# A fused attention and wide-convolution kernel: the value phase cut into half turns, with outputs one tile behind

## The chip, the cores and the metric

The kernel runs on one core of a Trainium2 chip. The metric is the device time of one execution in microseconds (us). Engines are called by the names of the profile: PE (TensorE matmul) and PEld (its weight loads), DVE (VectorE), ACT (ScalarE), POOL (GpSimd) and SP (SyncE, which here issues nearly all transfers).

## The reference, cut to what matters

The input is `x[8, 192, 128, 128]` in float32. Two layers follow each other:

```
h   = groupnorm(x)                                  # 32 groups of 6 channels
qkv = depthwise3x3(w_qkv @ h)                       # 576 channels
q,k = l2norm over the pixels;  attn = softmax(q k^T * temperature)   # 4 heads of 48
x1  = x + w_proj @ (attn @ v)
out = x1 + wide_row_convolution(groupnorm(x1)) + bias
```

The kernel multiplies attention and projection into one 192x192 matrix per image (`m16`), so that the output of an image is `v @ m + x`.

## The kernel before, in words

The program first takes layer 0 image by image (8 images), then layer 1 in a second block. The change touches layer 0 alone. Float32 values are held as pairs of f16, a high half that ACT copies out of PSUM and a low half (value minus high) that DVE makes.

**Units.** An image has 32 quads of four rows. The pointwise product makes a quad in five blocks of channels: three for q and k (t = 0, 1, 2) and two for v (t = 3 with 128 channels and t = 4 with 64). One quad of one block is a unit: PE runs `pointwise` (five matmuls of 512 columns, L782), ACT `y_high` (L639), DVE `y_low` (L1094), and SP stores it to DRAM from `ystage` (L397). `ystage` has one buffer for each block t, so `y_high` of a quad waits until the store of the quad before of the same block has landed (`y_stored[t]`).

**Tiles.** The 3x3 convolution works on 22 tiles of six rows. A tile is loaded from DRAM across partitions (`load_tile` for q and k, 1560 KB; `load_values` for v, 780 KB, into one of two buffers) and multiplied with band matrices (`taps`, L792: 36 matmuls of 96 columns for a bank of four channel groups).

**Phases.** Each image has a q phase, in which PE runs the taps of q and k and a gram matrix (L810) with pointwise units of the q and k blocks between them, a short attention step, and a value phase. Both go in 11 turns of two tiles. The last two turns are "late" ones: `MAIN` = 9 turns are regular, and turns 9 and 10 hold units that belong to the next work (in the q phase the v blocks of quads 0 to 4; in the value phase the q and k blocks of quads 0 to 4 of the next image, which are normalised there as well, after its statistics are summed: `stats_sums`, `stats_final`, `stats_columns`). `EARLY` = 5 is how many quads are ahead of the tiles. In the value phase of all images but the last, SP also loads rows of the next image (`load` into `stage`) and DVE takes their statistics (`stats_load`, two operations, L1038 and L1039).

**A value tile.** Three banks of taps; each is copied to `vrow` by `value_high` (ACT, L661) and `value_low` (DVE, L1113), and gives back one of two accumulators only after `value_low`. Then come three pairs of rows: `transpose_pair` (PE, six transposes into a single bank, L838), `copy_transposed` (DVE, L1117, which frees that bank), `output_pair` (PE, ten matmuls with `m16` and six that add x, L851 and L855), `z_pair` (ACT, two copies of the bank: f16 to `z_out`, L670, and f32 to `zf`, L673), `z_low` (DVE, `zf` minus the high half, L1123), and `add_pair` (POOL, sums of `zf` and its square, L583, L584, L586). `store_z` (SP, L422) writes the tile; the next tile's `z_pair` waits until it has landed.

**Order on PE in a regular value turn**, before: taps of tile 0 (all three); P, T0, P, T1 with P a pointwise unit and T a transposed pair; tap group, T2, tap group, output 0, tap group of tile 1, output 1; P, output 2, T0, P, T1, P, P... and at the end, for tile 1, T2, the last unit and outputs 0, 1, 2 in a row. The other engines have their lists in the same order, each written by hand; waits are on counting semaphores.

**Transfers.** SP issues in program order and waits in program order: the load of tile 1 of the next turn (`load_values(b, it + 1, 1, ...)`) is the last but one thing in its list for a turn, behind all stores of the turn, and the load of tile 0 is the first of the next turn.

Of the kernel before, what the change touches and what calls it, by code (L numbers as in the profile page):

```python
# [7 lines left out]
GROUPS, GC = 32, 6  # L8
# [33 lines left out]
EARLY = 5  # L42
# [16 lines left out]
def conv_kernel(nc, x, w_qk, w_dw, masks_in, select_in, w_proj_t, temperature, wide_w, wide_t, bias,  # L59
# [7 lines left out]
    with ctx:  # L67
# [186 lines left out]
        def q_slot(it, i, late):  # L254
            if late:
                return [(n, t, Q_SET[(n * NV + t) % 3]) for n in early(it, i) for t in range(NQ, NB)]
            return [(it * PER + EARLY + i, t, Q_SET[t]) for t in range(NQ)]

        def v_slot(it, i, late):
            if late:  # L260
                return [(n, t, V_SET[t]) for n in early(it, i) for t in range(NQ)]
            return [(it * PER + EARLY + i, t, V_SET[(i * NV + t) % 3]) for t in range(NQ, NB)]

# [8 lines left out]
        def halves(engine, body):  # L272
            with engine.Fori(0, MAIN // 2) as j:
                body((j, 0))
                body((j, 1))
# [42 lines left out]
        def _(sp):  # L318
# [107 lines left out]
            def rows_for(it, s):  # L426

                return LOADS if isinstance(it, int) and it == MAIN else it * PER + EARLY + 2 * s

            def q_refill(b, u, i, late, ahead):  # L430

                it = turn(u)
                if not late and not (isinstance(it, int) and it == MAIN - 1):
                    after_norm(b, quad(u, EARLY + 1 + i)[0])
                    load(b, quad(u, EARLY + 3 + i), 3)
                elif not late and i < 2 and ahead:
                    after_norm(b, quad(u, EARLY + 1 + i)[0])
                    load(b + 1, quad((0, 0), i), 2)
# [5 lines left out]
            def v_refill(b, u, i, late):  # L444
                it = turn(u)
                if late:
                    n = (it - MAIN) * PER + i
                    after_norm(b + 1, n)
                    load(b + 1, quad((0, 0), n + 2), 3)
                else:  # L450
                    after_stats(b + 1, quad(u, EARLY + i)[0])
                    if isinstance(it, int) and it == MAIN - 1 and i > 0:
                        load(b + 1, quad((0, 0), i - 1), 3)
                    else:
                        load(b + 1, quad(u, EARLY + 2 + i), 2)

            def q_turn(b, u, late, ahead):
# [12 lines left out]
                if final:  # L470
                    load_values(b, 0, 1, 4)
                else:
                    load_tile(b, it + 1, 1, rows_for(it, 1))
                store_y(b, q_slot(it, 2, late))
                q_refill(b, u, 2, late, ahead)

            def v_turn(b, u, late, ahead):
                it = turn(u)
                final = late and it == ITERS - 1
                work = not late or ahead  # L480
                owner = b + 1 if late else b
                if not final:
                    load_values(b, it + 1, 0, rows_for(it, 0))
                if work:
                    store_y(owner, v_slot(it, 0, late))
                if ahead:
                    v_refill(b, u, 0, late)
                if work:
                    store_y(owner, v_slot(it, 1, late)[0:1])
                store_z(b, it, 0, PAIRS_T)  # L490
                if final and ahead:
                    sp.wait_ge(v_full, 2 * BANKS_V + (b + 1) * TILES * BANKS_V)
                    settled(sp)
                    load_tile(b + 1, 0, 0, 2)
                if work:
                    store_y(owner, v_slot(it, 1, late)[1:])
                if ahead:
                    v_refill(b, u, 1, late)
                if work:
# [1056 lines left out]
```

## Time and profile before

| | |
|---|---|
| median of 3 runs | 6817.98 us (6809.89 to 6823.52) |
| the profiled execution, its own time | 6799.46 us |
| its span, first to last instruction | 6797.8 us |
| mean granted TensorE clock | 0.953 |
| PE busy, share of the span | 5864.5 us, 86% |
| DVE, ACT, POOL | 58%, 44%, 27% |

The statistics of the first image end at about 103 us. The first attention matrix is done at 569.6 us and the last one at 5747.8 us, so an image takes (5747.8 - 569.6) / 7 = 739.7 us: some 375 us of q phase and attention and some 365 us of value phase. Layer 1 takes the last 745 us. Times below are from the start of the span.

### The profile page before, as it was taken

Reading aid. Unit: us, or ns where it says so; the run is one execution under the profiler, and the core shown is the slowest. Engines: PE = TensorE matmul, PEld = TensorE weight load, DVE = VectorE, ACT = ScalarE, POOL = GpSimd, SP = SyncE. Lnnn points to the kernel's source line nnn. Section 1 sums busy time; section 2 is a strip of 40 time slices with the busy share of each in tenths; the row PEclk is TensorE's granted clock in tenths of the full one; section 3 lists DMA queues with packets and bytes.
Section 4 is the critical chain, followed back from the end, with each engine's and each line's share of the span. In section 5 each row is a group of like instructions: output and inputs, shape, how many; then the busy total and the mean of one; then the engine's idle time right before and its main releaser. Section 6 shows DMA issues by size and latency. Waiting matters only on the chain. (4 is left out here: it accounts for less than half of the span.)

```text
span 6797.8 us, 225471 instructions
## 1 busy us (share of the span) xinstructions
PE 5864.5 (86%) x87058; PEld 4889.2 (72%) x87058; DVE 3961.9 (58%) x7448; ACT 2975.6 (44%) x6260; POOL 1844.8 (27%) x1682
## 2 busy tenths in 40 slices
PE   1898889887998899888998799888988899977777
PEld 0786668766886678766876688667876687767777
DVE  6555566456655665556555665566656664555565
ACT  0443344333443344334433344334433443447777
POOL 7003620164004510362005500451026200641111
PEclk9998999999998999999999899999999999989998
DMA  6884578655974589566865588458945785559998
GB/s 149 209 219 139 160 186 222 162 158 164 224 202 134 159 210 222 142 175 174 223 159 172 157 222 211 138 154 207 228 141 164 187 226 139 145 167 299 303 296 269
DMA packets 1067135, 1293.70 MB, mean 190 GB/s; under 512 B 109616, under 2 KB 875776, under 8 KB 1036032
## 3 DMA queue, kind: packets, MB, share of 16 engines
q1 hardware_dynamic: 1041152, 1187.92, 65.1%
q0 software_dynamic: 25600, 100.67, 5.1%
q8 instruction: 241, 3.95, 0.2%
q14 instruction: 142, 1.16, 0.1%
HBM read 774.16 MB, written 514.22 MB: 190 GB/s over the span
## 5 line engine op out<-in xcount | busy, mean ns | idle before, releaser
L792 PE MATMUL bank<-bands,space 128*128 128x96 f16 x57024 | 2641.4, 210 | 218.8 <-DMA space<-yv_scratch 133.0
L792 PEld LDWEIGHTS bank<-bands,space 128*128 128x128 f16 x57024 | 2571.9, 100 | 279.4 <-issue 183.7
L1094 DVE TENSOR_TENSOR space<-bank,space 128x512 f16<-128x512 f32 (+1 forms) x1280 | 882.3, 689 | 715.8 <-ACT space L639 714.1
L639 ACT ACTIVATE space<-bank 128x512 f16<-128x512 f32 (+1 forms) x1280 | 766.9, 599 | 930.6 <-PE bank L782 593.3
L1108 DVE TENSOR_TENSOR rows_sp<-bank,rows_sp 128x384 f16<-128x384 f32 x1056 | 578.7, 557 | 877.6 <-ACT rows_sp L654 874.7
L654 ACT ACTIVATE rows_sp<-bank 128x384 f16<-128x384 f32 x1056 | 514.1, 491 | 1167.7 <-PE bank L792 1165.5
L782 PE MATMUL bank<-xa_hi,w 128*128 (+2 forms) x2560 | 781.2, 387 | 115.6 <-DVE xb L1087 79.4
L592 POOL MEMSET space<- 128x384 f32 x8 | 3.3, 418 | 3009.3 <-DVE m L1175 3009.3
L583 POOL TENSOR_TENSOR sq<-space 128x384 f32<-128x384 f32 x512 | 497.3, 971 | 1168.4 <-ACT space L673 1120.2
L782 PE MATMUL bank<-xb,w 128*128 (+2 forms) x2560 | 773.7, 384 | 0.6 <-issue 0.6
L1469 ACT ACTIVATE mixed_out<-bank,shift,t_sd 128x128 f32<-128x128 f32 x1536 | 555.2, 476 | 174.4 <-PE bank L1451 103.0
L661 ACT ACTIVATE rows_sp<-bank 128x384 f16<-128x384 f32 x528 | 258.4, 491 | 837.2 <-PE bank L792 469.0
L851 PE MATMUL bank<-m,rows_sp 128*128 128x192 f16 x5120 | 580.2, 247 | 41.4 <-ACT space L673 40.8
L1502 DVE SCALAR_TENSOR_TENSOR mixed_out<-bank,t_s,mixed_out 128x128 f32<-128x128 f32 x1536 | 432.7, 344 | 281.8 <-ACT mixed_out L1469 278.1
L586 POOL TENSOR_TENSOR space<-space,sq 128x384 f32<-128x384 f32 x512 | 575.5, 1124 | 40.2
L1123 DVE TENSOR_TENSOR space<-space 128x384 f16<-128x384 f32 x512 | 432.0, 855 | 218.9 <-ACT space L673 217.9
L584 POOL TENSOR_TENSOR space<-space 128x384 f32<-128x384 f32 x512 | 552.2, 1079 | 0.0
L1447 PE MATMUL bank<-wide,zin 128*128 128x128 f16 x1536 | 375.1, 244 | 154.1 <-DVE mixed_out L1502 127.6
L782 PE MATMUL bank<-xa_lo,w 128*128 (+3 forms) x1280 | 491.5, 384 | 0.0
L782 PEld LDWEIGHTS bank<-xb,w 128*128 128x128 f16 (+1 forms) x2560 | 259.3, 101 | 304.8 <-issue 15.6
L1113 DVE TENSOR_TENSOR rows_sp<-bank,rows_sp 128x384 f16<-128x384 f32 x528 | 292.2, 556 | 312.0 <-ACT rows_sp L661 304.4
L851 PEld LDWEIGHTS bank<-m,rows_sp 128*128 128x128 f16 x5120 | 392.5, 98 | 105.9 <-issue 41.4
(149 smaller groups left out, 8092.6 us busy)
## 6 DMA issues: line engine op xcount, KB each, us to landing
space<-y_scratch SPq DMA_DIRECT2D x176, 1560.0 KB, 8.1
y_scratch<-space SPq DMA_DIRECT2D x768, 260.0 KB
space<-yv_scratch SPq DMA_DIRECT2D x176, 780.0 KB, 6.2
stage<-in_x SPq DMA_DIRECT2D x480, 256.0 KB, 3.9
zin<-z_scratch SPq DMA_DIRECT2D x64, 1536.0 KB, 8.0
out<-mixed_out POOLq DMA_DIRECT2D x64, 1536.0 KB, 8.9
z_scratch<-space SPq DMA_DIRECT2D x168, 576.0 KB, 4.9
stage<-in_x SPq DMA_DIRECT2D x736, 128.0 KB, 4.9
```

The costliest lines, as they stand in the source:

```text
L583: nc.gpsimd.tensor_tensor(sq[:, :], zf[:, slot, :], zf[:, slot, :], ALU.mult).then_inc(pool_step, 1)
L584: nc.gpsimd.tensor_tensor(sum_z, sum_z, zf[:, slot, :], ALU.add).then_inc(pool_step, 1)
L586: nc.gpsimd.tensor_tensor(sum_q, sum_q, sq[:, :], ALU.add).then_inc(z_summed, 1)
L639: nc.scalar.activation(ystage[0:m, t, :, 0, 1:1 + W], rows(bank[0:m, :]), ACT.Copy).then_inc(y_hi, 1)
L654: nc.scalar.activation(tile_out(q, 0), tile_in(s, q), ACT.Copy).then_inc(qk_hi, 1)
L782: last = nc.tensor.matmul(bank[0:c1 - c0, :], w1[:, low, wblk, c0:c1], win[blk], start=k == 0, stop=k == len(PRODUCTS) - 1, skip_group_che ...
L792: last = nc.tensor.matmul(bank[:, i * BAND:(i + 1) * BAND], tile[:, g_in + i, y_low, dx:dx + W], bands[:, w_low, g_band + i, dx, :], start ...
L851: nc.tensor.matmul(out_ps, vt[:, r, blk * P:(blk + 1) * P], m16[:, low, wblk, :], start=n == 0, stop=False, skip_group_check=True)
L1094: nc.vector.tensor_tensor(ystage[0:m, t, :, 1, 1:1 + W], rows(bank[0:m, :]), ystage[0:m, t, :, 0, 1:1 + W], ALU.subtract).then_inc(y_split, 1)
L1108: nc.vector.tensor_tensor(tile_out(q, 1), tile_in(s, q), tile_out(q, 0), ALU.subtract)\
L1469: last = nc.scalar.activation(mixed_out[:, s, c, :], psum[3 + q % 3][:, k * W:(k + 1) * W], ACT.Identity, scale=sd[:, c // GC:c // GC + 1] ...
L1502: last = nc.vector.scalar_tensor_tensor(mixed_out[:, s, c, :], psum[q % 3][:, k * W:(k + 1) * W], sc[:, c // GC:c // GC + 1], mixed_out[:, ...
```

## The change: half turns in the value phase

- **Half turns.** The value phase goes tile by tile (`v_tile`, `values`). On PE a tile is: tap group 0; T2 and output 0 of the tile before; tap group 1; output 1 of the tile before; tap group 2; output 2 of the tile before; then P, T0, P, T1, P. The outputs lag one tile. `pe`'s wait for an output bank now names `z_split` too.
- **z's lower half from PSUM.** `z_low` is two `scalar_tensor_tensor` instructions (192 elements each) that read the PSUM bank, scale it and subtract the high half, instead of one `tensor_tensor` on `zf`. `z_pair` makes its first copy without waiting for `z_split` and `z_summed`; only the second one waits for `z_summed`.
- **Transfers.** In a regular turn SP issues load, refill, `store_z` of the tile before, stores of three units for each half. The load for tile (it+1, s) comes at the head of half s.
- **Counts.** `EARLY` becomes `EARLY_Q` = 4, `EARLY_V` = 6 and `EARLY_S` = 5. Regular value turns hold 52 units of v (54 before), late ones 12 of q and k (15 before); the q phase holds 84 units of q and k and 12 of v (81 and 10 before); the program's prologue four quads in place of five. In the q phase `load_tile(b, it + 1, 1)` moves behind the turn's last stores and last refill.
- **Late turns.** In the first late half `stats_sums` follows output 0, two quads are normalised and there are no units; then three, three and six units.

```
-            def v_turn(b, it, late, first, ahead):          # PE
-                for q in range(AHEAD if first else 0, BANKS_V):
-                    value_taps(b, it, 0, q)
-                pointwise(owner, slots[0][0:1])
-                transpose_pair(b, it, 0, 0)
...
+            def v_tile(b, it, s, owner, units, first=False):
+                last_t, last_s = before(it, s)
+                for q in range(BANKS_V):
+                    if not (first and q < AHEAD):
+                        value_taps(b, it, s, q)
+                    if not first:
+                        if q == 0:
+                            transpose_pair(b, last_t, last_s, 2)
+                        output_pair(b, last_t, last_s, q)
+                for rp in range(2):
+                    pointwise(owner, units[rp:rp + 1])
+                    transpose_pair(b, it, s, rp)
+                pointwise(owner, units[2:3])
...
+            def v_main(b, u, ahead, first=False):           # SP
+                it = turn(u)
+                load_values(b, it + 1, 0, rows_for(it, 0))
+                if ahead:
+                    v_refill(b, u, 0)
+                if not first:
+                    store_z(b, *before(it, 0), PAIRS_T)
+                store_y(b, v_units(it, 0))
+                load_values(b, it + 1, 1, rows_for(it, 1))
+                if ahead:
+                    v_refill(b, u, 1)
+                store_z(b, *before(it, 1), PAIRS_T)
+                if ahead:
+                    v_refill(b, u, 2)
+                store_y(b, v_units(it, 1))
...
+            def v_tile(b, it, s, owner, units, quads, norms=(), first=False):   # DVE
+                last_t, last_s = before(it, s)
+                if not first:
+                    copy_transposed(b, last_t, last_s, 2)
+                value_low(b, it, s, 0)
+                if not first:
+                    z_low(b, last_t, last_s, 0)
+                for at in quads[0:1]:
+                    stats_load(b + 1, at)
+                value_low(b, it, s, 1)
+                if not first:
+                    z_low(b, last_t, last_s, 1)
+                for at in quads[1:]:
+                    stats_load(b + 1, at)
+                value_low(b, it, s, 2)
+                for at in norms:
+                    normalise_scale(owner, at)
+                if not first:
+                    z_low(b, last_t, last_s, 2)
+                for rp in range(2):
+                    copy_transposed(b, it, s, rp)
+                    y_low(owner, units[rp:rp + 1])
+                y_low(owner, units[2:3])
...
+            def values(b, it, s, first=False):              # ACT, then y_high of the half's units
+                for q in range(BANKS_V):
+                    value_high(b, it, s, q)
+                    if not first:
+                        z_pair(b, *before(it, s), q)
...
                 if not final:
                     load_tile(b, it + 1, 1, rows_for(it, 1))   # q phase, SP: now after store_y and q_refill of slot 2
...
-                nc.vector.tensor_tensor(lo, zf[:, rp, :].rearrange("p (r g c) -> p r g c", r=2, c=CG), hi, ALU.subtract)\
-                    .then_inc(z_split, 1)
+                for i in range(2):
+                    hi, lo = [z_out[:, :, 2 * rp + i, half, :] for half in range(2)]
+                    bank = z_bank(s, rp)[:, i * C:(i + 1) * C].rearrange("p (g c) -> p g c", c=CG)
+                    last = nc.vector.scalar_tensor_tensor(lo, bank, 1.0 / UP ** 2, hi, ALU.mult, ALU.subtract)
+                last.then_inc(z_split, 1)
```

## Rows read from the trace of the kernel before

**Rows 1.** Stretches: regular value turns, late ones, q phase; last image's regular turns.

```profile
core 0: us, PE busy (x) PEld busy (x) DVE busy (x) ACT busy (x) POOL busy (x), PEclk, DMA share, GB/s
1314.00:1593.00 279.00, 237.44 (x3340) 191.25 (x3341) 162.91 (x266) 102.42 (x213) 162.42 (x157) 0.96 0.56 158
1593.00:1680.00 87.00, 60.24 (x751) 47.88 (x747) 58.59 (x97) 36.00 (x69) 37.98 (x39) 0.88 0.63 167
1700.00:2010.00 310.00, 308.32 (x5104) 259.22 (x5103) 179.05 (x304) 146.53 (x274) 0.00 (x0) 1.00 0.88 219
5749.00:5995.00 246.00, 228.06 (x3291) 183.48 (x3291) 133.57 (x211) 100.01 (x207) 155.37 (x154) 0.98 0.49 139
```

**Rows 2.** Waits in eight regular turns (1340 to 1585 us): total us, times, longest.

```profile
ACT space L639 <- DMA yv_scratch<-space: 25.4, 13, 3.5
PE bank L792 <- DMA space<-yv_scratch: 19.8, 8, 4.2
```

**Rows 3.** PE in time, from one regular turn of the last image: start, length.

```profile
5910.48 0.59 PE L782 MATMUL bank<-xa_hi,w 128*128 x2
...
5911.56 0.50 PE L838 MATMUL bank<-ident,rows_sp 128*128 128x128 f16 x6
5911.99 0.62 PE L782 MATMUL bank<-xa_hi,w 128*64 x2
...
5913.19 0.59 PE L851 MATMUL bank<-m,rows_sp 128*128 128x192 f16 x5
...
5927.08 1.69 PE L792 MATMUL bank<-bands,space 128*128 128x96 f16 x36
5928.61 0.58 PE L851 MATMUL bank<-m,rows_sp 128*128 128x192 f16 x5
...
5929.72 1.69 PE L792 MATMUL bank<-bands,space 128*128 128x96 f16 x36
```

**Rows 4.** Groups by line, 1340 to 1585 us: busy, mean ns.

```profile
L1123 DVE TENSOR_TENSOR space<-space 128x384 f16<-128x384 f32 x48 | 38.7, 818 | 19.1 <-ACT space L673 19.1
L1094 DVE TENSOR_TENSOR space<-bank,space 128x512 f16<-128x512 f32 (+1 forms) x45 | 30.8, 685 | 31.3 <-ACT space L639 31.3
L1113 DVE TENSOR_TENSOR rows_sp<-bank,rows_sp 128x384 f16<-128x384 f32 x48 | 26.7, 556 | 26.9 <-ACT rows_sp L661 25.9
L1117 DVE COPY rows_sp<-bank 128x768 f16<-128x768 f16 x45 | 24.8, 550 | 24.5 <-PE bank L838 24.4
L1038 DVE BATCH_NORM_STATS2 stats<-stage 128x512 f32 (+1 forms) x24 | 16.3, 677 | 0.0
L639 ACT ACTIVATE space<-bank 128x512 f16<-128x512 f32 (+1 forms) x45 | 27.1, 603 | 51.4 <-PE bank L782 26.0 <-DMA yv_scratch<-space 25.4
L661 ACT ACTIVATE rows_sp<-bank 128x384 f16<-128x384 f32 x48 | 23.6, 491 | 83.6 <-PE bank L838 44.4 <-PE bank L792 39.2
```

**Rows 5.** The page's group of DVE's scalar_tensor_tensor on PSUM, in layer 1.

```profile
L1502 DVE SCALAR_TENSOR_TENSOR mixed_out<-bank,t_s,mixed_out 128x128 f32<-128x128 f32 x1536 | 432.7, 344 | 281.8 <-ACT mixed_out L1469 278.1
```

**Rows 6.** Issues, us to landing: 1399 to 1402, 1383 to 1387, 1600 to 1608, 1700 to 2010 us.

```profile
yv_scratch<-space SPq DMA_DIRECT2D x1, 260.0 KB, 2.9
...
yv_scratch<-space SPq DMA_DIRECT2D x1, 260.0 KB, 8.6
...
space<-yv_scratch SPq DMA_DIRECT2D x1, 780.0 KB, 4.3
...
space<-y_scratch SPq DMA_DIRECT2D x20, 1560.0 KB, 7.6
```

**Rows 7.** PE in time, the late value turns up to the next image.

```profile
1592.60 3.22 PE L792 MATMUL bank<-bands,space 128*128 128x96 f16 x72
...
1601.41 3.06 PE L792 MATMUL bank<-bands,space 128*128 128x96 f16 x36 [5.59 <-DVE rows_sp L1113]
...
1632.76 0.60 PE L782 MATMUL bank<-xa_hi,w 128*128 128x512 f16 x2 [2.85 <-DVE xb L1087]
...
1679.97 0.34 PE L819 MATMUL bank<-zeros 128*96 128x128 f16 x1 [4.93 <-issue]
```

More of the change, by code:

```diff
@@ L270, in turn, with halves @@
             return u[0] * 2 + u[1]
-        def halves(engine, body):
-            with engine.Fori(0, MAIN // 2) as j:
+        def halves(engine, body, first=0):
+            with engine.Fori(first, MAIN // 2) as j:
                 body((j, 0))
@@ L442, in q_refill, with v_refill @@
                         load(b + 1, quad((0, 0), n + 2), 2)
[L444 to L449, printed above, removed]
-                else:
[L451 to L455, printed above, removed]
+            def v_refill(b, u, i):
+                after_stats(b + 1, quad(u, EARLY_S + i)[0])
+                if isinstance(turn(u), int) and turn(u) == MAIN - 1 and i > 0:
+                    load(b + 1, quad((0, 0), i - 1), 3)
+                else:
+                    load(b + 1, quad(u, EARLY_S + 2 + i), 2)
             def q_turn(b, u, late, ahead):
@@ L686, in q_norm @@
             def q_norm(u, i, late):
-                it = turn(u)
-                none = late or (isinstance(it, int) and it == MAIN - 1 and i == PER - 1)
-                return None if none else quad(u, EARLY + 1 + i)
+                return None if late else quad(u, EARLY_Q + 1 + i)
             def q_turn(b, u, late, rooted):
@@ new lines, in values, with v_main, v_late @@
+            def values(b, it, s, first=False):
[3 more added lines that the diff above has]
+                        z_pair(b, *before(it, s), q)
+            def v_main(b, u, first=False):
+                it = turn(u)
+                for s in range(2):
+                    values(b, it, s, first and s == 0)
+                    y_high(b, v_units(it, s))
+            def v_late(b, it, ahead):
+                for s in range(2):
+                    if ahead and it == MAIN and s == 0:
+                        value_high(b, it, s, 0)
+                        z_pair(b, *before(it, s), 0)
+                        value_high(b, it, s, 1)
+                        root(b * 2 + 2, GROUPS + 2)
+                        z_pair(b, *before(it, s), 1)
+                        value_high(b, it, s, 2)
+                        z_pair(b, *before(it, s), 2)
+                        for n in ahead_quads(it, s):
+                            normalise_hi(b + 1, quad((0, 0), n))
+                        act.wait_ge(borders, 2 * (b + 2))
+                        settled(act)
+                    else:
+                        values(b, it, s)
+                        if ahead:
+                            units = ahead_units(it, s)
+                            step(b + 1, units[0:3], b + 1, quad((0, 0), ahead_quads(it, s)[0]))
+                            y_high(b + 1, units[3:4])
+                        if it == ITERS - 1 and s:
+                            z_pair(b, it, s, 0)
+                        if ahead:
+                            y_high(b + 1, units[4:])
@@ L1203, in q_norm @@
             def q_norm(u, i, late):
-                it = turn(u)
-                none = late or (isinstance(it, int) and it == MAIN - 1 and i == PER - 1)
-                return None if none else quad(u, EARLY + 1 + i)
+                return None if late else quad(u, EARLY_Q + 1 + i)
             def q_stats(b, u, i, late, ahead):
```

342 lines of the change are left out of this document (137 added, 205 removed).

## The prediction

> **What bounds the kernel now.** I read the table of stretches first. In the q phase PE is busy 308.3 of 310 us at a granted clock of 1.00: nothing but less PE work shortens it. In the regular value turns it is busy 237.4 of 279 us, in the late ones 60.2 of 87 us, each below full clock [rows 1]. So the value phase is where time can be had: 42 + 27 us an image, and no other engine is near full there (DVE 163 and POOL 162 of 279 us). The table also holds a natural experiment. The last image loads no rows of a next one and takes no statistics, and its nine regular turns take 246 us, 27.3 a turn, against 279 us, 31 a turn, before (over eight inner turns, 1340 to 1585 us, 30.6) [rows 1, 2].
>
> The waits say why. In eight inner turns PE's taps stand 19.8 us in eight stalls for the value load, one a turn [rows 2]: that load is the last but one in SP's list for a turn, behind the turn's stores, so it is issued just before its tile is due, and needs 4.3 us with the queue empty and more behind other transfers [rows 6]. A long stall is paid twice: 36 taps of the late turn took 3.06 us behind a stall of 5.59 us, 1.69 us at full clock [rows 3, 7]. That is a granted clock of 1.2 against 2.4 GHz.
>
> **PE's work in a half turn.** From starts in the last image: a tap group 5927.08 to 5928.61, 1.53; an output pair up to 5929.72, 1.11; a unit of 128 channels 1.08, one of 64 channels 1.20; a transposed pair 0.43 [rows 3]. A half is 3 x 1.53 + 3 x 1.11 + 3 x 1.14 + 3 x 0.43 = 12.6 us, 25.1 a turn. This is the floor: 5.5 us under 30.6.
>
> **What the new order does to each wait**, in us after tap group 0 of a half starts, PE at its floor. Tap groups start at 0, 3.1 and 5.7, the units and transposes at 8.4 to 12.6.
>
> *Value load.* It is issued when the third tap group is done, 7.5, for the half two later, that is 17 us ahead. Its 19.8 us per eight turns (2.5 a turn, and about 1 us of slow clock) go.
>
> *Value banks.* Taps end to T0: ACT 0.49 and DVE 0.56 [rows 4], 1.3 us with hand-offs, under output 2 and P (2.25 us). DVE's list before `value_low` 2 holds one `stats_load` (L1038 and L1039, 0.68 and 0.67) in the first half, two in the second: about 0.1 us of stall there in the undisturbed case.
>
> *z's lower half.* One 384-element operation at a mean of 0.818 [rows 4] becomes two of 192. The nearest rows are the same operation on PSUM with 128 elements at 0.344 [rows 5] and L1113 and L1094, 384 and 512 elements at 0.556 and 0.685 (1 ns an element) [rows 4]: 0.41 each, 0.82 in all. Bounds 0.69 (both at 0.344) and 1.11 (both at 0.556). I take 0.82: no change in DVE time; at 1.11 it would be 0.9 us more in a half that has some 2.5 us of DVE slack.
>
> *The store of the first unit.* This is what I expect to be late next. A half's units are blocks 3, 4, 3 or 4, 3, 4, so the third `y_high` waits until the first unit's store has landed, 3 us after on PE; `ystage` has one buffer per block. Behind that `y_high` stand, on ACT, `value_high` 0 of the next half, and behind its `y_low`, on DVE, `copy_transposed` 2 and `value_low` 0, which tap group 2 needs. T0 is done at 10.0, its copy (0.55) at 10.5, the first `y_low` (0.69) at 11.2; SP issues at 11.4. Landing was 2.9 us after issue with the queue nearly empty and 8.6 us behind two value loads and a z store [rows 6]. In the new list the store stands behind one value load (7.5), one 384 KB refill (8.2 to 9.3) and the z store (10.3). The value load lands at 7.5 + 4.3 = 11.8. What follows goes at an estimated 250 GB/s, the q phase's 219 GB/s over its share of 0.88 [rows 1]: 384 KB in 1.5, 576 KB in 2.3 and 260 KB in 1.0 us, so the unit lands at 16.6, 5.2 us after issue; if the three overlap their fixed part, nearer to 15.9. I take 16.3. Then 0.60 + 0.69 + 0.55 + 0.56 and hand-offs, 2.5 [rows 4]: `value_low` 0 is done at 18.8, where tap group 2 is due at 12.6 + 5.7 = 18.3. The second half has another refill of 1.1 us ahead of its stores: 19.9. So the halves last 18.8 - 5.7 = 13.1 and 14.2, a turn 27.3; I take 27.5, with 0.2 for the clock. Bounds: 25.1 (lands in 3 us) and 33.7 (8.6 us, below). The Trainium skill ("DMA: Bandwidth & Descriptors", Queues, rings and completion order) says that each of the 16 engines takes the descriptors of a ring in ring order. The trace agrees (2.9 against 8.6 us), and it speaks against this change: it moves the value load right in front of the stores.
>
> *Ends.* The first half has no outputs to do (3 x 1.11 + 0.43, 3.8 us, which move into the late part) and the last regular turn two units less (2.2 us). Nine turns: 9 x 27.5 - 6.0 = 241.5 against 279 [rows 1]: **-37.5 us an image**. Bounds -59 and +18.
>
> *Late turns.* 1592.60 to 1679.97, 87.4 us, 60.2 of them busy [rows 1, 7]. Work: three units fewer (-3.4), the lagging outputs (+3.8), some 2 us of slow clock gone: 59. Of the 27 us idle, 5.59 are `stats_columns` on DVE ahead of the last `z_low` and of `value_low`: now a tap group, T2 and an output cover 3 of them. The wait of 2.85 for a quad's normalisation [rows 7], seen twice, goes, since a quad is normalised one half ahead. The wait of 4.93 at the end stays. The new first late half has no units between its transposes, so each waits for its copy, and the last half has six units with two of each block and so the store wait. I put the idle time at 10: 69, **-18.4 us**, bounds 0 and -25. The gain is least sure here.
>
> *Q phase.* Three units of q and k and two of v come in, 5 x 1.1 = **+5.5 us** on a full engine [rows 1]. The tile load that moves behind the last stores is issued some 8 us later than now; its tile is due about 20 us after, and it lands in 7.6 [rows 6]: hidden. With that cover gone, rival 3.
>
> **Sum.** An image with a next one: -37.5 - 18.4 + 5.5 = -50.4; seven of them -353. Last image, no refills and no statistics: unit stores land in 4 us or so, 25.6 a turn, 9 x 25.6 - 6.0 = 224.4 against 246, and +5.5: -16. Prologue, three units less: -3. In all -372, of the profiled execution's 6799.5: 6427.5. The median of the runs shown is 6818.0, 18.5 above that execution, so 6446 for a median; I say 6445.
>
> **Rivals.**
> 1. *The store wait becomes the clock of the loop (slower).* If the first unit's store lands 8.6 us after issue, as behind two loads [rows 6], it is 20.0 + 2.5 = 22.5, and a half lasts 22.5 - 5.7 = 16.8, a turn 33.7. Image: +18 - 10 + 5.5 = +14; seven of them +95, with the last image and the prologue about +75: 6890. It decides from where an image is even, 18 halves x p - 6 + 69 + 5.5 = 279 + 87.4, p = 16.6, a landing 8.4 us after issue. For it: such a landing is in the trace. Against: it stood behind 780 KB more than the new list has.
> 2. *Half the gain.* DVE's list (three copies, three `value_low`, z, units and 1.5 statistics, about 9.9 us a half) and the store wait add rather than overlap: halves of 14.8, turns of 29.6, 9 x 29.6 - 6 = 260.4, -18.6 an image, the late turns -10: -23 x 7 - 10, about 6645.
> 3. *The q phase starts to wait.* The DMA share there is 0.88 [rows 1]. If the later tile load costs 3 us in each of 11 turns, +33 an image: -50 + 33 = -17, with the last image 6680.
> 4. *PE's floor is met.* Turns of 25.2, late turns -25: -58 - 25 + 5.5 = -78 an image: about 6260.
> 5. *No change.* It needs gains and losses to cancel; nothing speaks for it.
>
> **Chances.** Forecast (6350 to 6550) 0.55; half the gain 0.2; floor 0.1; q phase 0.05; slower 0.08; no change 0.02. From the floor's upper part to the half gain's: 6290 to 6650 holds 8 in 10. What a measurement can tell from no change is about 0.2%: faster 0.90, same 0.02, slower 0.08.
>
> **What would show it.** PE's waits for the value load at 0; regular turns of 27.5 us; ACT L639 waiting for `yv_scratch` stores about once in a half, 2 to 4 us each; DVE's z operation twice as often, 0.4 us each; the q phase still over 99% busy and 5.5 us longer; the late part at 69 us. Wrong would be: PE waiting on L1113 for several us in every half (rival 1 or 2), or PE idle for y tiles in the q phase (3).

## The result, and the profile after

The changed kernel takes 6580.15 us (median of 4 runs, 6563.59 to 6589.35) against 6813.93 us before (6800.33 to 6823.52) in the same session: ratio 0.9656, 95% interval 0.9629 to 0.9682, 234 us less. The prediction said 6445 us and 6290 to 6650: the direction and the range held, but a third of the forecast gain of 372 us is missing. The profiled execution has a span of 6580.9 us.

The stretches of the kernel after, as in [rows 1]: regular value turns of the second image, its late turns, the q phase, and the last image's regular turns.

```profile
1300.00:1544.00 244.00, 216.05 (x3194) 177.98 (x3191) 139.32 (x305) 92.50 (x203) 139.35 (x151) 0.99 0.61 176
1558.00:1614.00 56.00, 43.69 (x610) 35.51 (x610) 40.43 (x73) 28.27 (x56) 29.39 (x34) 0.94 0.68 169
1640.00:1970.00 330.00, 323.81 (x5333) 271.34 (x5331) 187.63 (x318) 151.93 (x284) 0.00 (x0) 0.99 0.88 215
5564.00:5791.00 227.00, 221.58 (x3382) 184.69 (x3380) 117.98 (x267) 98.68 (x212) 148.15 (x160) 1.00 0.53 154
```

PE's share in the regular turns rises from 0.85 to 0.885 (216.05 of 244 us) and the clock to 0.99, but the last image's 0.976 (221.58 of 227) is not reached. The waits in those regular turns, which answer to [rows 2] (total us, times, longest):

```profile
ACT space L649 <- DMA yv_scratch<-space: 95.2, 17, 6.6
DVE space L1116 <- ACT space L649: 90.0, 17, 6.4
...
PE bank L804 <- DVE rows_sp L1135: 24.9, 16, 2.3
```

No wait of PE for the value load is left. In its place PE's tap group 2 (counted from 0 as in the prediction, so the third and last of a half) waits once a half for DVE (L1135), DVE (L1116) for ACT, and ACT for a unit's store: the chain that the prediction named, found in 16 of 17 halves. One half in time, from the timeline of each engine (start, length; in brackets the idle time before). SP:

```profile
1381.37 0.36 SPq L428 DMA_DIRECT2D space<-yv_scratch  x1
1382.09 1.09 SPq L389 DMA_DIRECT2D stage<-in_x  x2
1384.04 0.61 SPq L434 DMA_DIRECT2D z_scratch<-space  x1
1385.11 7.55 SPq L409 DMA_DIRECT2D yv_scratch<-space  x3
```

ACT, the third `y_high`:

```profile
1390.73 0.60 ACT L649 ACTIVATE space<-bank 128x512 f16<-128x512 f32 x1 [5.20 <-DMA yv_scratch<-space]
```

PE, tap group 2 of this half and of the next:

```profile
1379.48 1.70 PE L804 MATMUL bank<-bands,space 128*128 128x96 f16 x36 [2.31 <-DVE rows_sp L1135]
...
1393.05 1.70 PE L804 MATMUL bank<-bands,space 128*128 128x96 f16 x36 [1.02 <-DVE rows_sp L1135]
```

From one group 2 to the next: 5.6 us to the store's issue (1385.11), 5.6 until ACT gets the buffer (1390.73), 2.3 to the taps (1393.05), 13.6 us, over PE's own 12.5. The other half of a turn, with two refills, takes 15.0 (1408.10). SP, then ACT, in it:

```profile
1398.07 0.60 SPq L434 DMA_DIRECT2D z_scratch<-space  x1
1399.02 1.43 SPq L389 DMA_DIRECT2D stage<-in_x  x2
1400.71 7.06 SPq L409 DMA_DIRECT2D yv_scratch<-space  x3
...
1405.63 0.60 ACT L649 ACTIVATE space<-bank 64x512 f16<-64x512 f32 x1 [6.01 <-DMA yv_scratch<-space]
```

The store is issued later, 7.7 us in, and ACT has the buffer 4.9 us after that.

Cut at DVE's `m_split` (L1199 of the changed kernel) and PE's `stats_sums` (L876) and gram zeros (L831, at both ends of the q phase), from their starts in the trace, means over the seven images with a next one (the turn without the first of each image):

| us an image | before | after |
|---|---|---|
| q and k phase | 352.3 | 363.2 |
| attention | 23.3 | 24.9 |
| value phase up to `stats_sums` | 289.3 | 255.7 |
| `stats_sums` to the next image | 74.8 | 67.5 |
| image | 739.7 | 711.4 |
| a regular turn (two halves) | 31.0 | 28.9 |

### The profile page after: what moved, and what is told of

Read it like the earlier page. It is cut to its first block and busy times, and to the rows that moved or that the text cites. A ratio compares the mean times of both kernels' runs of the same rounds, so it can differ in the third digit from the quotient of the medians.

```text
span 6580.9 us, 224675 instructions
## 1 busy us (share of the span) xinstructions
PE 5770.6 (88%) x87058; PEld 4843.9 (74%) x87058; DVE 3797.0 (58%) x7960; ACT 2935.6 (45%) x6260; POOL 1667.5 (25%) x1682
## 5 line engine op out<-in xcount | busy, mean ns | idle before, releaser
L804 PEld LDWEIGHTS bank<-bands,space 128*128 128x128 f16 x57024 | 2544.2, 99 | 353.5 <-DVE rows_sp L1135 202.7
L1116 DVE TENSOR_TENSOR space<-bank,space 128x512 f16<-128x512 f32 (+1 forms) x1280 | 881.1, 689 | 1323.9 <-ACT space L649 1323.2
L1130 DVE TENSOR_TENSOR rows_sp<-bank,rows_sp 128x384 f16<-128x384 f32 x1056 | 572.5, 556 | 699.5 <-ACT rows_sp L665 687.5
L794 PE MATMUL bank<-xa_hi,w 128*128 (+3 forms) x2560 | 774.7, 384 | 62.2 <-issue 29.9
L794 PE MATMUL bank<-xb,w 128*128 (+3 forms) x2560 | 766.2, 381 | 0.0
L593 POOL TENSOR_TENSOR sq<-space 128x384 f32<-128x384 f32 x512 | 423.6, 827 | 1059.8 <-ACT space L683 1012.6
L596 POOL TENSOR_TENSOR space<-space,sq 128x384 f32<-128x384 f32 x512 | 511.9, 1000 | 40.1
L594 POOL TENSOR_TENSOR space<-space 128x384 f32<-128x384 f32 x512 | 514.0, 1004 | 0.0
L1147 DVE SCALAR_TENSOR_TENSOR space<-bank,space 128x192 f16<-128x192 f32 x1024 | 313.3, 346 | 122.7 <-ACT space L683 120.5
L822 PEld LDWEIGHTS bank<-rows_sp 128*96 128x96 f16 x4096 | 349.5, 123 | 43.5 <-issue 13.2
```

The source lines that it names most:

```text
L594: nc.gpsimd.tensor_tensor(sum_z, sum_z, zf[:, slot, :], ALU.add).then_inc(pool_step, 1)
L596: nc.gpsimd.tensor_tensor(sum_q, sum_q, sq[:, :], ALU.add).then_inc(z_summed, 1)
L794: last = nc.tensor.matmul(bank[0:c1 - c0, :], w1[:, low, wblk, c0:c1], win[blk], start=k == 0, stop=k == len(PRODUCTS) - 1, skip_group_che ...
L804: last = nc.tensor.matmul(bank[:, i * BAND:(i + 1) * BAND], tile[:, g_in + i, y_low, dx:dx + W], bands[:, w_low, g_band + i, dx, :], start ...
L1116: nc.vector.tensor_tensor(ystage[0:m, t, :, 1, 1:1 + W], rows(bank[0:m, :]), ystage[0:m, t, :, 0, 1:1 + W], ALU.subtract).then_inc(y_split, 1)
L1130: nc.vector.tensor_tensor(tile_out(q, 1), tile_in(s, q), tile_out(q, 0), ALU.subtract)\
```

## The experiments

Differences between kernels are taken from their ratios, times 6814 us, as each ratio is to the kernel before on the same chip. A turn is two halves, from one tap group 2 to that two halves later (before_early: from one turn's first tap group to the next one's), mean over seven images without each one's first; the floor of 25.1 us is the prediction's.

| run | median us | ratio to before, 95% | turn |
|---|---|---|---|
| changed kernel | 6580.2 | 0.9656 (0.9629 to 0.9682) | 28.9 |
| before_early | 6612.6 | 0.9723 (0.9697 to 0.9748) | 27.8 |
| load_behind | 6623.5 | 0.9715 (0.9682 to 0.9748) | 29.9 |
| load_act | 6753.1 | 0.9916 (0.9887 to 0.9945) | 32.0 |
| spread | 6475.9 | 0.9508 (0.9480 to 0.9536) | 27.3 |
| z_behind | 6379.9 | 0.9371 (0.9344 to 0.9399) | 25.5 |
| old_z | 6591.4 | 0.9682 (0.9651 to 0.9712) | 29.0 |
| tile0_behind | 6560.7 | 0.9642 (0.9622 to 0.9662) | 29.0 |
| z_tile | 6327.3 | 0.9302 (0.9285 to 0.9318) | 25.3 |
| q_behind | 6796.6 | 0.9982 (0.9967 to 0.9997) | 28.8 |
| q_first | 6593.4 | 0.9704 (0.9689 to 0.9718) | 28.8 |
| best | 6413.3 | 0.9430 (0.9414 to 0.9446) | 25.3 |
| q_ahead | 6438.9 | 0.9455 (0.9428 to 0.9483) | 25.5 |

### How much is the value load alone

```diff
@@ before, v_turn on SP
+                if not final:
+                    load_values(b, it + 1, 1, rows_for(it, 1))
                 if ahead:
                     v_refill(b, u, 1, late)
                 if work:
                     store_y(owner, v_slot(it, 2, late))
                 if ahead:
                     v_refill(b, u, 2, late)
-                if not final:
-                    load_values(b, it + 1, 1, rows_for(it, 1))
```

> The kernel before, with only the second value load of a turn issued earlier in SP's list, ahead of the second refill, the third slot's stores and the third refill. It does one part of the change alone: the value load's lead. Theory (PE's stall for the value load, 2.5 us a turn and the clock behind it, is worth some 3 us in each of nine turns of eight images; nothing else changes): 100 to 220 us less than the kernel before, ratio 0.968 to 0.985, no stall of PE for the load left. Rival (the load is only one of several things that end at the same moment, and the unit stores behind it become late in its place): under 50 us.

189 us less than before, and PE has no stall for the load left. So moving one DMA in the old order is worth four fifths of what the whole change brings (234 us). Its value phase up to `stats_sums` takes 261.9 us against 255.7 in the changed kernel, but by the prediction's sum 6.0 us of work leave that part (3.8 of outputs, 2.2 of units), and before_early's regular turn is the shorter one, 27.8 us against 28.9. By the whole image the two traces are 1.1 us apart (712.5 and 711.4): the changed kernel's value phase is 14.0 us shorter to its end, and its q phase and attention are 12.9 us longer, 5.5 of them, by the same sum, units that moved there. The ratios differ by more, 45 us over the run; the kept trace of before_early is of its fastest execution (6595.7 us). So as made, the new order of taps, outputs and units brought little beside the moved load.

### What the first unit's store stands behind

```diff
@@ load_behind: v_main on SP, second half alike
-                load_values(b, it + 1, 0, rows_for(it, 0))
                 if ahead:
                     v_refill(b, u, 0)
                 if not first:
                     store_z(b, *before(it, 0), PAIRS_T)
-                store_y(b, v_units(it, 0))
+                store_y(b, v_units(it, 0)[0:2])
+                load_values(b, it + 1, 0, rows_for(it, 0))
+                store_y(b, v_units(it, 0)[2:])
```

> The changed kernel, with the value load of each half put between the second and the third unit's store of that half, so that the first unit's store has only the refill and the z store ahead of it in SP's list. Theory (the store of a half's first unit is late because it stands behind 780 KB of value load; ACT, then DVE, then the second tap group wait for it): the store lands in some 4 us instead of 5.3, ACT's waits for yv_scratch fall by 1 to 2 us a half, the halves from 14.3 to 13.0 to 13.6 us, and the whole by 60 to 130 us against the changed kernel (ratio to the kernel before 0.947 to 0.957). The value load then has some 3 us less of a lead and is still 13 us ahead of its use. Rival A (the halves are set by DVE's list, not by the store): within 15 us of the changed kernel. Rival B (bandwidth of the engines sets the landing, not the order): the same, within 15 us.

```diff
@@ load_act: ACT, v_main (the late turns alike); SP's load_values go
                     values(b, it, s, first and s == 0)
+                    load_values(b, it + 1, s, rows_for(it, s))
                     y_high(b, v_units(it, s))
```

> The changed kernel, with all value loads of the value phase issued from ScalarE's queue, behind the third value_high and output copy of a half, and no longer from SP's. Theory (order within one queue delays the stores): the first unit's store no longer stands behind the 780 KB, 60 to 130 us less than the changed kernel, as for the load behind the stores. Rival (the 16 DMA engines are shared by both queues, and the load is issued at the same moment, so the store is as late as before): within 15 us of the changed kernel. If the load behind the stores gains and this one does not, it is the traffic in flight that counts and not the queue.

```diff
@@ z_behind: v_main on SP
                 if ahead:
                     v_refill(b, u, 0)
+                store_y(b, v_units(it, 0)[0:1])
                 if not first:
                     store_z(b, *before(it, 0), PAIRS_T)
-                store_y(b, v_units(it, 0))
+                store_y(b, v_units(it, 0)[1:])
...
                     v_refill(b, u, 1)
-                store_z(b, *before(it, 1), PAIRS_T)
-                if ahead:
                     v_refill(b, u, 2)
-                store_y(b, v_units(it, 1))
+                store_y(b, v_units(it, 1)[0:1])
+                store_z(b, *before(it, 1), PAIRS_T)
+                store_y(b, v_units(it, 1)[1:])
```

> The changed kernel, with the z store of each half (576 KB) put behind the first unit's store instead of directly ahead of it; the value load stays where it is. In the run with the value load behind the second store, the first unit's store still landed 4.9 us after its issue, directly behind the z store. Theory (the store's landing is set by what is issued directly ahead of it and is still in flight, the z store, and its issue waits for z's lower half): the store is issued 0.3 to 1 us earlier and lands 3 to 4 us after issue; ACT's wait for yv_scratch falls by 1.5 to 2.5 us a half; 60 to 130 us less than the changed kernel. The z store then lands 2 us later, which ACT's first output copy of the next half may wait for. Rival (the store takes 4.5 to 5 us in this traffic whatever is ahead of it): within 20 us of the changed kernel.

The first two theories fell: both kernels are slower than the changed one, by 40 us (the two intervals just meet) and 177 us. SP and ACT of load_behind:

```profile
1384.83 1.10 SPq L389 DMA_DIRECT2D stage<-in_x  x2
1389.08 0.61 SPq L434 DMA_DIRECT2D z_scratch<-space  x1
1390.16 2.22 SPq L409 DMA_DIRECT2D yv_scratch<-space  x2
...
1395.19 0.61 ACT L651 ACTIVATE space<-bank 128x512 f16<-128x512 f32 x1 [4.63 <-DMA yv_scratch<-space]
```

The value load is no longer ahead, and ACT still gets the buffer 5.0 us after the issue, against 5.6. What is still directly ahead is the z store. With that behind the first store (PE's tap group 2, SP, then ACT, of z_behind):

```profile
1388.04 1.70 PE L805 MATMUL bank<-bands,space 128*128 128x96 f16 x36
...
1389.92 0.35 SPq L428 DMA_DIRECT2D space<-yv_scratch  x1
1390.63 1.10 SPq L389 DMA_DIRECT2D stage<-in_x  x2
1393.67 0.41 SPq L409 DMA_DIRECT2D yv_scratch<-space  x1
1394.40 0.59 SPq L434 DMA_DIRECT2D z_scratch<-space  x1
...
1397.49 0.60 ACT L650 ACTIVATE space<-bank 128x512 f16<-128x512 f32 x1 [3.41 <-DMA yv_scratch<-space]
```

3.8 us from issue to ACT, although in this half the value load and the refill stand where they stood. The half is then 5.6 + 3.8 + some 2.5 = 11.9 us by the store's chain, under PE's 12.5: PE's stall ahead of group 2 is 0.06 us a half on the mean, the turn 25.5 us, all but the floor, and the time 194 us less than the changed kernel's, more than was expected.

The two halves of a turn gain in different ways. Means over seven images, in us: the issue of the first unit's store after the start of group 2, and from there until ACT has the buffer.

| run | first half: issue | to ACT | second half: issue | to ACT |
|---|---|---|---|---|
| changed kernel | 5.82 | 6.05 | 7.64 | 4.84 |
| load_behind | 6.69 | 5.62 | 7.58 | 5.48 |
| load_act | 6.64 | 6.80 | 8.11 | 5.62 |
| z_behind | 5.76 | 3.97 | 5.98 | 4.29 |

In the first half z_behind's store is issued as before and is through 2.1 us sooner. In the second it is issued 1.7 us sooner: SP no longer has to issue the z store, which waits for z's lower half, and then the third refill, ahead of it. That refill moves too in this half, ahead of both stores, so this half does not tell the two moves apart. load_behind lost on the issue in the first half (0.9 us later) and on the landing in the second; why its issue is later is open.

The z store's own landing is waited for in turn, at little cost. The waits of z_behind, 1300 to 1520 us, and the same row of the changed kernel in that stretch:

```profile
ACT space L650 <- DMA yv_scratch<-space: 50.9, 14, 4.3
...
ACT space L680 <- DMA z_scratch<-space: 15.9, 15, 3.8
```

```profile
ACT space L649 <- DMA yv_scratch<-space: 83.9, 15, 6.6
```

In load_act the load is on another queue, issued right ahead of the half's units, and the wait got longer in both halves. SP, then ACT, of load_act, in a second half:

```profile
1397.63 8.02 SPq L409 DMA_DIRECT2D yv_scratch<-space  x3
...
1393.73 0.34 ACTq L629 DMA_DIRECT2D space<-yv_scratch  x1
...
1403.53 0.60 ACT L659 ACTIVATE space<-bank 64x512 f16<-64x512 f32 x1 [6.99 <-DMA yv_scratch<-space]
```

5.9 us from issue to ACT, against 4.9 in the second half shown of the changed kernel. A queue of its own did not take 780 KB out of the store's way; here it started them closer to it, 3.9 us ahead and not 5.8. This is one placement of the load; whether an ACT issue as early as SP's would have been neutral was not run.

Why two small shifts cost so much is in the clock. PE in load_behind:

```profile
1382.89 2.79 PE L806 MATMUL bank<-bands,space 128*128 128x96 f16 x36 [2.48 <-DVE rows_sp L1137]
```

After a stall of 2.48 us the 36 taps take 2.79 us, after one of 2.31 in the changed kernel 1.70. From the start of group 2 to the next tap group is 6.8 to 7.1 us at PE's pace and at full clock, and over 7.9 where the clock fell: 11 of 112 halves in the changed kernel, 39 in load_behind, 64 in load_act, none in z_behind (of seven images, from the starts in the trace). The granted clock of these stretches is 0.80 to 0.83, and 1.00 in all the others. In the first three kernels all 114 such halves follow a stall of 1.8 us or more; 50 others with such a stall kept the clock, and so did all 172 with a shorter one.

The Trainium skill ("DMA: Bandwidth & Descriptors", Queues, rings and completion order) says that each DMA engine takes the descriptors of a ring in ring order. z_behind agrees: with the z store behind the unit's store and not ahead of it, 6.05 us became 3.97 in the first half. load_act, with its load on another ring, shows that the order within a ring was not all.

### Taking the list out from behind the wait

```diff
@@ spread: ACT, values(); SP stores this unit at the head of the next half
                 for q in range(BANKS_V):
                     value_high(b, it, s, q)
                     if not first:
                         z_pair(b, *before(it, s), q)
+                    if q == 0:
+                        y_high(b, late)          # third unit of the half before
@@ DVE, v_tile()
                     z_low(b, last_t, last_s, 0)
+                y_low(b, late)
```

> The changed kernel, with the third unit's copies, y_high on ACT and y_low on DVE, and its store moved behind value_high 0 and value_low 0 and the first output's copies of the next half; PE's order and SP's loads are as in the changed kernel. The same store of the first unit is waited for, but nothing that the second tap group needs is queued behind that wait. Theory (the wait matters only because value_high 0 and value_low 0 stand behind it): halves of 13.0 to 13.5 us, tap group gap 1 to 2 at 2.7 to 3.2 us instead of 3.9 to 5.1, 80 to 150 us less than the changed kernel. Rival A (DVE's list sets the half): DVE has the same work, so no change, within 15 us. Rival B (the wait is only moved to value_high 1): a gain of under 40 us.

101 us less, and from tap group 1 to tap group 2 (start to start) it is 2.64 us in every half, a tap group and an output with no stall: PE's stall for group 2 was this chain and no other. But the halves are now 12.7 and 14.4 us on the mean. The wait is elsewhere; the waits of spread, 1300 to 1544 us:

```profile
PEld bank L857 <- DVE rows_sp L1142: 24.9, 16, 2.9
...
ACT space L684 <- DMA z_scratch<-space: 22.0, 13, 2.9
```

The transposes wait for `value_low` 2, behind DVE's list, which waited for the first output copy, which waits for the z store (issued 1386.59, with 780 KB and two refills ahead; its buffer free at 1393.90). The z store stands in the way in both orders.

### The form of z

```diff
@@ old_z: DVE, z_low()
-                for i in range(2):
...
+                nc.vector.tensor_tensor(lo, zf[:, rp, :]..., hi, ALU.subtract).then_inc(z_split, 1)
```

> The changed kernel, with z's lower half again made by one tensor_tensor of 384 elements from the float32 copy, and ACT's wait for z_split ahead of its copies, as in the kernel before. Theory (two operations of 345 ns take the place of one of 818 ns, 0.13 us of DVE time each pair, with slack around; the form of z is not where the gain comes from): 0 to 20 us slower than the changed kernel (ratio to the kernel before 0.965 to 0.969). Rival (z's lower half holds GpSimd's shared access or the ACT copy, and its form carries a large part of the gain): 50 us or more slower.

The run also puts ACT's wait for z's lower half back ahead of its second copy and takes PE's out. Its interval overlaps that of the changed kernel; the ratios differ by 18 us. The form is no large part of the gain. The new one costs 344 ns an operation, as in [rows 5] though each has 192 elements and not 128. The 102 of them keep DVE busy for 31.1 us, 0.61 a pair, as the second starts before the first is done: under my lower bound of 0.69, where I took 0.82.

```profile
L1147 DVE SCALAR_TENSOR_TENSOR space<-bank,space 128x192 f16<-128x192 f32 x102 | 31.1, 344 | 7.5 <-ACT space L683 7.5
```

### The end of an image

In the changed kernel SP issues the next image's first tile load (1560 KB) directly ahead of the unit stores, and the fourth unit waits. ACT, then PE:

```profile
1611.54 0.61 ACT L649 ACTIVATE space<-bank 128x512 f16<-128x512 f32 x1 [9.38 <-DMA y_scratch<-space]
...
1614.90 0.84 PE L831 MATMUL bank<-zeros 128*96 128x128 f16 x6 [9.36 <-DVE space L1116]
```

```diff
@@ tile0_behind: v_late on SP; z_tile also stores the first unit ahead of the z store
+                        store_y(b + 1, ahead_units(it, s)[0:3])
                         if it == ITERS - 1 and s:
...
                             load_tile(b + 1, 0, 0, 2)
-                        store_y(b + 1, ahead_units(it, s))
+                        store_y(b + 1, ahead_units(it, s)[3:])
```

> The changed kernel, with the next image's first tile load (1560 KB) put behind the first three unit stores of the last half turn. Theory (the wait of 9.4 us at the end of an image is the fourth unit's y_high behind a store that stands behind this load): the wait falls to 4 to 6 us, seven times: 25 to 40 us less than the changed kernel, ratio to the kernel before 0.960 to 0.962. Rival (the tile load itself becomes late for the q phase): the wait moves to PE's first taps of the image and nothing is gained.

> The kernel with the z store behind the first unit's store, with the same order in the late turns, and the next image's first tile load behind the first three units of the last half. Theory (the orders act at different places, a regular half and the end of an image, so that their gains add): 15 to 35 us less than the kernel with the z store moved alone (6380), ratio to the kernel before 0.933 to 0.936; the value phase's regular turns stay at 25.4 us. Rival (the end of an image is set by DVE's list, not by the store): within 10 us of it.

PE's wait at this place in tile0_behind, whose edit is the first alone:

```profile
1604.77 0.85 PE L832 MATMUL bank<-zeros 128*96 128x128 f16 x6 [5.76 <-DVE space L1117]
```

9.36 became 5.76 (9.4 and 5.7 on the mean of seven ends), and `stats_sums` to the next image 67.5 became 64.1, 24 us over seven ends; the ratios differ by 10 us, with overlapping intervals, less than was expected, so only the trace carries this one. In z_tile, which adds both late orders to z_behind, the time falls by a further 47 us, to 6327: it beats both kernels. That is more than was expected. An image is 5.1 us shorter in the two traces: 3.8 in this end and 1.3 in the q phase, where the two kernels do not differ.

### The second tile load of a q turn

In the changed kernel this load waits for the third slot's stores, as with `EARLY_Q` = 4 its rows are theirs too, so its old place ahead of them is no longer open. It is issued 0.7 us ahead of the next turn's first stores; the second row is the `y_high` that waits for one of them (SP, then ACT):

```profile
1726.79 0.37 SPq L420 DMA_DIRECT2D space<-y_scratch  x1
1727.49 2.48 SPq L409 DMA_DIRECT2D y_scratch<-space  x3
...
1737.85 0.61 ACT L649 ACTIVATE space<-bank 128x512 f16<-128x512 f32 x1 [5.83 <-DMA y_scratch<-space]
```

PE has a wait in this phase that the kernel before does not have there (1640 to 1970 us):

```profile
PE bank L804 <- DVE rows_sp L1130: 6.2, 6, 2.3
```

The order of the lists (ACT's `y_high`, then its copy of the taps, then DVE's) suggests that it comes from ACT's wait. No run took the one away and left the rest as it was.

```diff
@@ q_behind: q_turn on SP (q_first: behind q_slot 0's first store only)
                 store_y(b, q_slot(it, 0, late))
+                load_tile(b, it, 1, tile_rows(it))
...
-                if not final:
-                    load_tile(b, it + 1, 1, rows_for(it, 1))
@@ q_ahead, on z_tile
                 store_y(b, q_slot(it, 2, late))
+                if not final:
+                    load_tile(b, it + 1, 1, rows_for(it, 1))
                 q_refill(b, u, 2, late, ahead)
-                if not final:
-                    load_tile(b, it + 1, 1, rows_for(it, 1))
```

> The changed kernel, with the second tile load of a q turn (1560 KB) put behind the stores of the next turn's first slot instead of directly ahead of them. Theory (5.8 us of the q phase's 11.3 us of growth are waits for the y stores that stand behind this load): the q phase falls by 3 to 5 us an image, 25 to 45 us in all, ratio to the kernel before 0.959 to 0.962. Rival (the tile is then late for its half turn, or the DMA engines are the limit and the wait moves): no gain, or up to 30 us slower, with PE waiting for y_scratch.

> The changed kernel, with the q turn's second tile load (1560 KB) put behind the first of the next turn's three slot-0 stores, not behind all three of them as in the run that lost 216 us. Theory (the q phase waits some 6 us an image for y stores that stand behind this load, and the whole loss of the other order came from the tile being late): ACT's waits for y_scratch fall, the tile is late by less than 1 us, the q phase falls by 2 to 4 us an image, 15 to 30 us in all. Rival (the tile load has no slack at all: each us that it starts later is paid by PE's taps): 10 to 60 us slower than the changed kernel, with PE waiting for y_scratch.

> The kernel of the run with both orders (z store behind the first unit's store in all halves, next image's first tile load behind three units), and the q turn's second tile load behind the first slot-0 store. Theory: what the q order is worth alone it is worth here too, 15 to 30 us less than without it, ratio to the kernel before 0.929 to 0.933. Rival (no slack in the tile load): 10 to 60 us more than without it.

> The kernel with the z store behind the first unit's store and the late order (ratio 0.930 to the kernel before), with the q turn's second tile load put ahead of the third refill instead of behind it: the opposite direction of the two q orders that lost. Theory (the changed kernel's q phase waits some 6 us an image for y stores that are issued 0.7 us behind a tile load of 1560 KB; issued some 3 us earlier, the load leaves them a clearer queue): the q phase falls by 2 to 5 us an image, 15 to 40 us in all, ratio 0.924 to 0.928. Rival A (the DMA engines are the limit in this phase, and the refill is then what the stores stand behind): within 12 us of that kernel. Rival B (SP waits for the third slot's stores to land with the refill queued behind that wait, and the refill becomes late for DVE): 10 us or more slower, with waits on the stage tiles.

All four lose: 222 us (q_behind) and 33 (q_first) against the changed kernel, 87 (best, which is z_tile with q_first's order) and 104 (q_ahead) against z_tile. In q_behind ACT's wait did go, and a larger one came, PE's for the tile. Whole-run waits of q_behind:

```profile
ACT space L650 <- DMA y_scratch<-space: 70.7, 19, 10.2
...
PE bank L805 <- DMA space<-y_scratch: 234.5, 89, 11.8
```

ACT's is 436.5 us in 204 times in the changed kernel. In q_ahead the refill, queued behind SP's wait for the stores, is late for DVE (rival B):

```profile
DVE stage L1106 <- DMA stage<-in_x: 104.6, 60, 3.8
```

In q_first the tile is a little late for PE (10.6 us in 11 waits that the changed kernel does not have), and PE's waits for DVE's rows in this phase grow from 47.7 to 77.6 us over the run. What makes them grow is open. The changed kernel's place for this load is the best of the four tried. The DMA share of the phase is 0.88 in the stretches; that this leaves no room is likely and not shown.

## Why the prediction was partly right

- **The value load's wait goes.** Right, and sized at about what before_early shows: 27.4 us an image in the value phase up to `stats_sums`, against my 2.5 + 1 a turn, some 31 for nine.
- **The first unit's store is late next.** The chain through the third `y_high`, `y_low`, the last copy and `value_low` 0 to tap group 2 is the one in the trace, and spread shows that it was all of that stall. **The terms were mis-sized**: 13.1 and 14.2 us a half by the sum, 27.3 a turn, against means of 14.2 and 14.8. In the first half the landing was 4.9 us in the sum, and 6.0 us went by until ACT had the buffer. In the second the landing is right (4.8), but the store is issued 7.6 us after tap group 2, not 6.8: the z store leaves 0.4 us later than the sum had it, and with the refill 2.6 us go by from its issue to the unit's, not 2.2. With nine turns worth 24.9 us (9 x 28.9 - 6 against 279) and not 37.5, that is 12.6 of the 22 us an image that are missing. The last image's turns come out at 25.5, as forecast (25.6).
- **The turn before.** "Eight inner turns, 30.6" is a misreading: the window of 245 us holds fewer. Eight turns run from 1340.7 to 1592.6 us, 31.5 each; the mean over seven images is 31.0. The forecast goes by the 279 us and does not hang on it.
- **What stands ahead of the store.** I had the value load land before the store and still named it as what speaks against the change. z_behind and load_behind say that it is the z store ahead of it that costs, by the landing in one half and mostly by the later issue in the other, and with it nearly all the distance from 28.9 to the floor.
- **z's lower half.** It took 0.61 a pair, under the lower bound of 0.69; it moves nothing.
- **Late turns.** The value phase's two parts fall by 40.9 us an image against 55.9; with 24.9 for the nine turns the late part gave 16.0 where I had 18.4. The wait that "stays" at 4.93 us became 9.36: the tile load directly ahead of the stores, which I had not costed, is most of the growth (5.76 with three stores put ahead of it).
- **The q phase.** 10.9 us longer, not 5.5. The step that failed is "hidden": the moved load is on time for PE, but it is directly ahead of the next turn's first stores, and ACT waits for these 43.3 us in one image's q phase, against 9.6 before. PE's taps wait 6.2 us for DVE's rows there. That this comes from ACT's wait is argued and not shown. Rival 3 named the phase and not this wait.
- **The rivals.** Rival 1's mechanism, the store's wait, sets the pace of the loop, as in the forecast itself, at 14.5 us a half and not 16.8, below its deciding point of 16.6: load_act, at 16.0, is nearly there, and nearly even with before. Half the gain (turns of 29.6, 6645) lies nearer to what was measured (28.9, 6580) than the forecast (27.5, 6445), but its cause, DVE's list and the store wait adding up, is hardly seen: in the half with two statistics the z store leaves only 0.2 us later after tap group 2 (5.0 against 4.8). Rival 4, PE's floor, is what z_behind and z_tile reach: in the regular turns with no matmul changed.
- **Sum.** Image 739.7 to 711.4, 28.4 less, where I had 50.4: regular turns 12.6 short, late 2.4, q 5.4, attention 1.6, together 22. From the start to the first attention matrix it is 7.1 us longer where the sum has 2.5 (-3 and +5.5), and from the last one to the end 25.4 shorter where it has 21.6.

## What to carry to other kernels

When a wait for a buffer sets a loop, look at what is issued just ahead of the store that frees it. Here a z store of 576 KB in that place cost 2.1 us until the buffer was free in one half; in the other, where a refill stood there too, it was 1.7 us of later issue and 0.6 until the buffer was free. Moving them brought 194 us in all, while 780 KB issued 3.7 us ahead could stay. Order a shared queue by who is waited for soonest, and try the one moved transfer in the old order first: it may hold most of the gain that a rewrite promises. How much of z_tile's gain over the kernel before (some 476 us) needs the half turns is open, as its order of stores was not run in the old order of turns. Judge each move by the stall it leaves and by the clock behind it: 0.8 us more of mean stall (1.66 to 2.43) made load_act's turn 3.1 us longer.

## What the runs showed of the hardware

- A transfer on another engine's queue did not leave the store alone: with 780 KB on ACT's queue it took 6.80 and 5.62 us from store to buffer in the first and second half, against 6.05 and 4.84 with the load on the store's own queue (in the second half shown, the load was 3.9 us ahead on ACT's queue and 5.8 on SP's).
- With 576 KB issued 1.1 us ahead of it on the same queue, a store's buffer was free after 6.05 us; with these behind it, after 3.97.
- Stalls of 2.31 and 2.48 us in the same loop were followed by 36 taps in 1.70 and 2.79 us.
- `scalar_tensor_tensor` from PSUM took 344 ns with 192 elements and 344 ns with 128.
